# One-hot chunks moved within the half, and one look-up table gathered in the last two halves

## The chip, the cores and the metric

The kernel runs on one core of a Trainium2 chip. The metric is device time in microseconds (us) of one execution. The core's engines run side by side and are ordered by semaphores alone: PE (matmul), DVE (vector), ACT (scalar), POOL (here: gathers by indirect DMA) and SP (here: plain loads).

## The reference

A recommendation tower over 2048 samples: each has 26 ids, one for each of 26 tables of 128-wide rows, and a dense row of 128 numbers.

```python
e = stack([tbl_f[ids[:, f]] for f in range(26)], axis=1)      # 2048 x 26 x 128
sd = einsum('bfd,bd->bf', e, dense)                           # each row with the dense row
ss = einsum('bfd,bgd->bfg', e, e)                             # each row with each row
z = concatenate([dense, sd, ss[:, iu, ju]], axis=1)           # pairs f < g only
h = maximum(concatenate([z, dense], 1) @ W_top1 + b_top1, 0)  # 607 -> 512
h = maximum(h @ W_top2 + b_top2, 0)                           # 512 -> 256
y = h @ W_top3                                                # 256 -> 1
```

Eight tables have 1000 rows; the others have 1250, 12500 or, one of them, 125000.

## The kernel before

The batch goes through in 8 halves of 256 samples (`half(k, first)` on each engine), each with two tiles of 128 samples (t = 0, 1). A half's rows come in two ways.

Eighteen tables (`GATHERED`) are fetched by POOL (`gather(k, t)`, line 301), one indirect DMA for each table and tile into `emb`; PE transposes them into `turn_ps` (`turn`, line 348) in five groups of up to four tables, and ACT or DVE copies each group into `embT` (`turn_copy`). The index of the next half for tile t is copied by DVE (`stage_next(k, t)`, line 738) as soon as `turn(k, t)` is done, and POOL waits for that copy.

Eight tables of 1000 rows (`HOT`) stay in SBUF as a high and a low part and are looked up by matmul: DVE compares the half's ids with the row numbers (`one_hot`, line 750), eight chunks of 125 rows for each table, and PE multiplies (`hot` and `look_up`, line 328), 16 matmuls for each table. Three one-hot buffers (`UNITS = 3`) go round: tables 0 to 2 of the next half are made ahead during the present half (`one_hot_ahead`, 24 chunks), tables 3 to 7 within the half (`one_hot_again`), as PE sets the buffers free.

Then `gram(k, t)` (line 367) multiplies each group of four samples with itself into `dots_ps`, 8 banks for each tile, two of them in turn; DVE and ACT each drain half of a bank (`dots_out`, DVE's at line 725). Layers 1 to 3 and the transposes back (`back`, line 395; `pair`; `layer1`, `layer2`, both at line 423; `layer3`, line 476) work on the half before, q = k - 1, and stand between the present half's steps. The order of every engine's work is written out by hand. PE's, from half 1 on: look-ups 0 to 3, each followed by a `back`; look-up 4; `pair`; look-ups 5 to 7; `turn(k, 0)` in three parts with `layer1` between; `gram(k, 0)`; `turn(k, 1)` with `layer2` between; `gram(k, 1)`; `layer3`. After half 7 a tail does the last half's layers. DVE's order before:

```python
stage_next(k, 0)
...
    for i in range(2):
        h1_lo_out(q, i)
dve.wait_ge(s_cast[0], 16 * (k + 2))
dve.wait_ge(hot_done, NH * (k + 1))
...
dots_out(k, 0, ..., {b: (b - 4, 1) for b in range(4, GB)})
...
            one_hot_ahead(4, 4)
...
dots_out(k, 1, {}, {b: (8 + 2 * b, 2) for b in range(GB)})
```

The last argument of `dots_out` says after which bank how many chunks are made.

Of the kernel before, what the change touches and what calls it, by code (L numbers as in the profile page):

```python
# [24 lines left out]
BATCH, TABLES, D = 2048, 26, 128  # L25
# [27 lines left out]
NG, NH = len(GATHERED), len(HOT)  # L53
TGROUPS = [list(range(a, min(a + 4, NG))) for a in range(0, NG, 4)]
GR = len(TGROUPS)
GB = JT // 4
UNITS = 3
HB = (NH + 1) // 2
# [29 lines left out]
def build(nc, ids_tiles, ids_hot, dense_t, tables, w1_dense, w1_pairs, b1, w2, b2, w3, y):  # L88
# [4 lines left out]
    with ctx:  # L93
# [10 lines left out]
        dense_hi, dense_lo = sb("dense_hi", [D, HALF], f32r), sb("dense_lo", [D, HALF], f32r)  # L104
        emb = sb("emb", [128, 2, NG * D])
        embT = sb("embT", [D, 2, JT, SPG, ROWS])
# [102 lines left out]
        def _(sp):  # L209
# [57 lines left out]
            def load_next(k):  # L267

                sp.wait_ge(onehot_ready, NH * (k + 1))
                load_cast(1, k + 1)  # L270
                sp.wait_ge(dense_split, k + 1)
                load_dense(k + 1)
                sp.wait_ge(onehot_ready, NH * (k + 1) + UNITS)
                load_cast(0, k + 2)

# [10 lines left out]
        @block.gpsimd  # L286
        def _(pool):
            pool.iota(row_id_i[:, :], [[1, HOT_CH]], base=0, channel_multiplier=HOT_CH).then_inc(s_rowid, 1)
            pool.memset(ident[:, :], 0.0).then_inc(s_ident, 1)
            pool.wait_ge(s_ident, 1)  # L290
            pool.affine_select(out=ident[:, :], in_=ident[:, :], compare_op=ALU.not_equal, fill=1.0,
                               base=0, pattern=[[-1, 128]], channel_multiplier=1).then_inc(s_ident, 1)

            def gather(k, t):
                if k is not None:
                    pool.wait_ge(index_ready[t], k)
                else:
                    pool.wait_ge(s_index, 16)
                pool.nop(nofuse=True)
                for n, table in enumerate(GATHERED):  # L300
                    pool.indirect_dma_start(  # L301
                        emb[:, t, n * D:(n + 1) * D], None, tables[table],
                        bass.IndirectOffsetOnAxis(index[:, t, table:table + 1], 0)).then_inc(gathered[t], 16)

            for t in range(2):
                gather(None, t)
            for k in range(1, NHALF):
                for t in range(2):
                    gather(k, t)
# [3 lines left out]
        def _(pe):  # L313
            def hot(k, n, first):

                b = n // 2
                if n % 2 == 0:
                    pe.wait_ge(hot_in, HB * k + b + 1)
                if first:
                    pe.wait_ge(split_lo, n + 1)  # L320
                pe.wait_ge(onehot_ready, NH * k + n + 1)
                out = hot_ps[b % 2][:, (n % 2) * HALF:(n % 2 + 1) * HALF]
                look_up(out, hot_hi[:, n, :], hot_lo[:, n, :], n % UNITS).then_inc(hot_done, 1)

# [14 lines left out]
            def turn(k, t, first, last, opening=False):  # L339

                if first == 0:
                    pe.wait_ge(gathered[t], 16 * NG * (k + 1))
                for g in range(first, last):
                    u = t * GR + g
                    if u >= 2 or not opening:
                        turn_drained(k, u - 2)
                    for m, n in enumerate(TGROUPS[g]):
                        mm = nc.tensor.transpose(turn_ps[u % 2][:, m * 128:(m + 1) * 128],  # L348
                                                 emb[:, t, n * D:(n + 1) * D], ident[:, :])
                    mm.then_inc(turn_full, 1)  # L350
# [205 lines left out]
        def turn_copy(eng, copy, k, t, g):  # L556

            u = t * GR + g
            eng.wait_ge(turn_full, 2 * GR * k + u + 1)
            w = len(TGROUPS[g])  # L560
            v = turn_ps[u % 2][:, 0:w * 128].rearrange("d (f s j) -> d j s f", f=w, s=SPG)
            copy(rows(t, 1 + TGROUPS[g][0], w), v).then_inc(turned_v if TURNS[u] == "v" else turned_a, 1)

# [30 lines left out]
        def _(act):  # L594
# [7 lines left out]
            def hot_out(k, b):  # L602
                w = min(2, NH - 2 * b)
                act.wait_ge(hot_done, NH * k + 2 * b + w)
                for t in range(2):
                    v = hot_ps[b % 2][:, 0:w * HALF].rearrange("d (f t j s) -> d t j s f", f=w, t=2, j=JT)
                    out = copy(rows(t, 1 + NG + 2 * b, w), v[:, t])
                out.then_inc(hot_in, 1)
# [114 lines left out]
        def _(dve):  # L723
# [21 lines left out]

            def one_hot(n, chunks=range(HOT_CH)):

                ids = ids_cast[0:HOT_K, n * HALF:(n + 1) * HALF]
                for c in chunks:
                    out = nc.vector.tensor_scalar(onehot[0:HOT_K, n % UNITS, c, :], ids, row_id[0:HOT_K, c:c + 1], None,  # L750
                                                  ALU.is_equal)
                if c == HOT_CH - 1:
                    out.then_inc(onehot_ready, 1)

            def one_hot_again(k, n):
                dve.wait_ge(hot_done, NH * k + n - UNITS + 1)
                one_hot(n)

# [7 lines left out]
            def dots_out(k, t, between={}, ahead={}):  # L766

                for b in range(GB):
# [6 lines left out]
                    if b in ahead:  # L775
                        one_hot_ahead(*ahead[b])

            def one_hot_ahead(first, count):

                for i in range(first, first + count):  # L780
                    one_hot(i // HOT_CH, [i % HOT_CH])

# [18 lines left out]
            def half(k, first):  # L801
# [9 lines left out]
                if first:  # L811
                    split(TJ)
                    dve.wait_ge(s_ids, 16)
                stage_next(k, 0)
                if not first:
                    for i in range(2):
                        h1_lo_out(q, i)
                dve.wait_ge(s_cast[0], 16 * (k + 2))
                dve.wait_ge(hot_done, NH * (k + 1))
                if first:  # L820
                    split(TJ + 1)
                dots_out(k, 0, {3: lambda: split(TJ + 2)} if first else {2: lambda: h1_lo_out(q, 2), 3: lambda: h1_lo_out(q, 3)},
                         {b: (b - 4, 1) for b in range(4, GB)})
                if first:
# [121 lines left out]
```

## Time and profile before

| | |
|---|---|
| median of 3 runs | 420.53 us (419.52 to 424.26) |
| profiled execution | 420.72 us |
| its span, first to last instruction | 418.4 us |
| granted TensorE clock, mean | 0.988 |
| busy: PE, DVE, ACT, POOL | 384.3, 295.1, 194.7, 276.3 us |

The rows come from one profiled execution, whose span is 2.3 us shorter than its own time. Times in rows are us from the span's start. A busy PE is pipelined: its matmuls overlap in the rows, so starts are compared, not durations.

### The profile page before, as it was taken

To read this page: it belongs to the slowest core of one execution; us is meant where nothing else is said; L and a number is where in the kernel's file an instruction comes from. 1 tells how busy PE (TensorE), PEld (TensorE's weight loads), DVE (VectorE), ACT (ScalarE), POOL (GpSimd) and SP (SyncE) were. 2 spreads that over 40 slices of the span, in tenths; PEclk is the share of its full clock that TensorE was granted. 3 is DMA by queue.
4 is the path that set the end of the run, shared out by engine and by line. 5 is a ranking of instruction groups with operands and counts; after the bars stand their busy time and mean duration, and the time that the engine had idled before them with its cause. 6 is when DMAs were issued, how large, how long until landed. Compare 5 with 4: busy or idle time off the path is not lost.

```text
span 418.4 us, 8578 instructions
## 1 busy us (share of the span) xinstructions
PE 384.3 (92%) x3176; PEld 371.8 (89%) x3176; DVE 295.1 (71%) x935; ACT 194.7 (47%) x613; POOL 276.3 (66%) x295
## 2 busy tenths in 40 slices
PE   0658689999999999999999999999999999999987
PEld 0648679999899998999899998999899998999977
DVE  5996669908794479917796379926897279935763
ACT  3436434356433753456533653356432654346532
POOL 6777777777777777767777577757777577760000
PEclk9999969999999999999999999999999999999999
DMA  7984423232233123232223122331233121330010
GB/s 213 261 250 140 168 66 90 62 109 52 65 94 114 51 71 89 53 112 57 67 90 117 42 63 66 82 108 45 71 89 112 46 64 53 94 115 1 14 40 1
DMA packets 16720, 36.57 MB, mean 87 GB/s; under 512 B 6103, under 2 KB 8023, under 8 KB 16680
## 3 DMA queue, kind: packets, MB, share of 16 engines
q0 software_dynamic: 9216, 18.89, 17.1%
q1 hardware_dynamic: 7464, 17.15, 13.2%
q8 instruction: 25, 0.41, 0.4%
q14 instruction: 15, 0.12, 0.1%
HBM read 36.01 MB, written 0.01 MB: 86 GB/s over the span
## 4 chain that ended last, share of the span: by engine, by line
PE 73%; DVE 13%; POOL 8%; issue 4%; DMA 1%; ACT 0%; POOLq 0%
PE hot_ps L328 26%; PE dots_ps L367 16%; PE misc_ps L423 14%; POOL emb L301 8%; PE turn_ps L348 7%; DVE onehot L750 7%; DVE dots L725 6%; PE misc_ps L395 3%; PE misc_ps L476 1%; PE misc_ps L409 1%; PE misc_ps L417 1%; PE misc_ps L415 1%; DMA emb<-tbl,index 1%; PE hot_ps L423 1%; PE turn_ps L423 1%
## 5 line engine op out<-in xcount | busy, mean ns | idle before, releaser
L301 POOL DMA_INDIRECT emb<-tbl,index x288 | 275.5, 957 | 98.0 <-issue 84.5
L750 DVE TENSOR_SCALAR onehot<-ids_cast,row_id 125x256 fp32r<-125x256 int32 x536 | 171.6, 381 | 7.3 <-DMA ids_cast<-ids_hot 3.0
L328 PE MATMUL hot_ps<-onehot,hot_hi 125*128 125x256 f32 x512 | 130.5, 293 | 14.7 <-DVE hot_lo L729 14.7
L367 PE MATMUL dots_ps<-embT 128*122 128x104 f32 x1024 | 127.5, 277 | 8.3 <-DVE dots L725 3.2
L367 PEld LDWEIGHTS dots_ps<-embT 128*122 128x122 f32 x1024 | 118.0, 189 | 17.3 <-DVE dots L725 12.3
L328 PE MATMUL hot_ps<-onehot,hot_lo 125*128 125x256 f32 x512 | 126.1, 285 | 0.0
L328 PEld LDWEIGHTS hot_ps<-onehot,hot_hi 125*128 125x128 f32 x512 | 99.2, 194 | 15.4 <-issue 11.7
L328 PEld LDWEIGHTS hot_ps<-onehot,hot_lo 125*128 125x128 f32 x512 | 99.4, 194 | 0.0
L596 ACT ACTIVATE dots<-dots_ps 32x104 f32<-32x104 f32 (+1 forms) x256 | 63.8, 249 | 55.1 <-PE dots_ps L367 52.2
L725 DVE COPY dots<-dots_ps 32x104 f32<-32x104 f32 x256 | 65.5, 256 | 33.7 <-PE dots_ps L367 29.5
L596 ACT ACTIVATE embT<-turn_ps 128x512 f32<-128x512 f32 (+1 forms) x64 | 39.8, 656 | 26.9 <-PE turn_ps L348 26.7
L596 ACT ACTIVATE embT<-hot_ps 128x256 f32<-128x256 f32 x64 | 28.1, 520 | 50.2 <-PE hot_ps L328 50.2
L348 PE MATMUL turn_ps<-ident,emb 128*128 128x128 f32 x288 | 41.9, 284 | 7.0 <-DMA emb<-tbl,index 6.3
L348 PEld LDWEIGHTS turn_ps<-ident,emb 128*128 128x128 f32 x288 | 33.8, 146 | 9.3 <-DMA emb<-tbl,index 6.7
L725 DVE COPY index<-ids_sb 128x26 int32<-128x26 int32 x16 | 2.9, 181 | 53.2 <-PE turn_ps L348 52.7
L596 ACT ACTIVATE pairs_all<-misc_ps 64x16 f32<-64x16 f32 (+14 forms) x124 | 14.5, 215 | 29.9 <-PE misc_ps L395 29.9
L423 PE MATMUL misc_ps<-pairs_hi,w1p_hi 128*128 128x256 f32 (+1 forms) x84 | 23.7, 282 | 0.0
L423 PE MATMUL misc_ps<-pairs_lo,w1p_hi 128*128 128x256 f32 (+1 forms) x84 | 23.7, 282 | 0.0
L423 PE MATMUL misc_ps<-pairs_hi,w1p_lo 128*128 128x256 f32 (+1 forms) x84 | 23.5, 280 | 0.0
L729 DVE TENSOR_TENSOR h_lo<-h,h_hi 128x256 fp32r<-128x256 f32 x32 | 13.0, 425 | 9.5 <-ACT h_hi L596 9.0
L632 ACT ACTIVATE h<-misc_ps,b1s 128x256 f32<-128x256 f32 x28 | 11.8, 472 | 13.7 <-PE misc_ps L423 13.7
L423 PE MATMUL misc_ps<-h_hi,w_hi 128*128 128x256 f32 x56 | 17.5, 313 | 0.0
(105 smaller groups left out, 342.2 us busy)
## 6 DMA issues: line engine op xcount, KB each, us to landing
ids_cast<-ids_hot SPq DMA_DIRECT2D x9, 640.0 KB
emb<-tbl,index POOLq DMA_INDIRECT x288
ids_cast<-ids_hot SPq DMA_DIRECT2D x9, 384.0 KB, 3.7
dots<-tbl SPq DMA_DIRECT2D x3, 448.0 KB
pairs_all<-tbl SPq DMA_DIRECT2D x3, 448.0 KB
dense<-dense_t SPq DMA_DIRECT2D x9, 128.0 KB, 2.0
h<-tbl SPq DMA_DIRECT2D x2, 448.0 KB
h<-w SPq DMA_DIRECT2D x1, 512.0 KB
```

Source lines behind the costliest of these rows:

```text
L301: pool.indirect_dma_start(emb[:, t, n * D:(n + 1) * D], None, tables[table], bass.IndirectOffsetOnAxis(index[:, t, table:table + 1], 0)).t ...
L328: mm = nc.tensor.matmul(out, part[:, c * D:(c + 1) * D], onehot[0:HOT_K, unit, c, :], start=(c == 0 and part is high), stop=(c == HOT_CH - ...
L348: mm = nc.tensor.transpose(turn_ps[u % 2][:, m * 128:(m + 1) * 128], emb[:, t, n * D:(n + 1) * D], ident[:, :])
L367: mm = nc.tensor.matmul(out[:, :, 0:COLS], group.rearrange("d s r -> d (s r)")[:, 1:PACKED + 1], group[:, :, 0:COLS], start=True, stop=True)
L395: mm = nc.tensor.transpose(ps[:, m * 128:m * 128 + PACKED], dots[0:PACKED, 2 * cp:2 * cp + 2, :].rearrange("p c g -> p (c g)"), ident[0:PA ...
L409: mm = nc.tensor.transpose(ps[:, s * 128:(s + 1) * 128], pairs[:, s, 0:128], ident[:, :])
L423: mm = nc.tensor.matmul(out, w, x, start=start and n == 0, stop=stop and n == len(terms) - 1)
L596: return nc.scalar.activation(out, in_, ACT.Copy)
L632: out = nc.scalar.activation(h1[:, m * HALF:(m + 1) * HALF], misc_ps[(LAYER1 + i) % 2][:, m % 2 * HALF:(m % 2 + 1) * HALF], ACT.Relu, bias ...
L725: return nc.vector.tensor_copy(out, in_)
L729: return nc.vector.tensor_tensor(out, full, high, ALU.subtract)
L750: out = nc.vector.tensor_scalar(onehot[0:HOT_K, n % UNITS, c, :], ids, row_id[0:HOT_K, c:c + 1], None, ALU.is_equal)
```

## The change

DVE makes the chunks of the next half's tables 0 to 2 at other places of the half. From half 1 on, the wait for the ids and the last look-up moves ahead of `stage_next(k, 0)`; eight chunks come right behind it, four after the two `h1_lo_out`, four beside banks 4 to 7 of `gram(k, 0)`, four between the turn copies, and four beside banks 1, 3, 5 and 7 of `gram(k, 1)`. In half 0 it is four beside `gram(0, 0)`, twelve between the turn copies and eight beside `gram(0, 1)`, one for each bank. Half 7 makes none, and SP's load of ids for a half that doesn't exist is left out.

In halves 6 and 7 (`EXTRA`) the first look-up table is gathered like the others: 19 indirect DMAs for each tile, a last turn group of three tables, and no chunks and no look-up for table 0. Semaphore counts are made up for by steps of two.

```diff
+EXTRA = (0, 0, 0, 0, 0, 0, 1, 1)
+NG_MAX = NG + max(EXTRA)
+def row_groups(k):
+    count = NG + EXTRA[k]
+    return [list(range(a, min(a + 4, count))) for a in range(0, count, 4)]
+def gathers_through(k):
+    return 16 * sum(NG + EXTRA[i] for i in range(k + 1))
...
-                sp.wait_ge(onehot_ready, NH * (k + 1) + UNITS)
-                load_cast(0, k + 2)
+                if k + 1 < NHALF:
+                    sp.wait_ge(onehot_ready, NH * (k + 1) + UNITS)
+                    load_cast(0, k + 2)
...
-                for n, table in enumerate(GATHERED):
+                for n, table in enumerate(ORDER[:NG + EXTRA[k]]):
...
             def hot(k, n, first):
+                if n < EXTRA[k]:
+                    return
...
-                    pe.wait_ge(gathered[t], 16 * NG * (k + 1))
+                    pe.wait_ge(gathered[t], gathers_through(k))
...
-                    for m, n in enumerate(TGROUPS[g]):
+                    for m, n in enumerate(row_groups(k)[g]):
...
             def one_hot_again(k, n):
-                dve.wait_ge(hot_done, NH * k + n - UNITS + 1)
-                one_hot(n)
+                before = n - UNITS
+                dve.wait_ge(hot_done, NH * k + (before + 1 if before >= EXTRA[k] else 0))
+                one_hot(k, n)
...
-            def one_hot_ahead(first, count):
-                for i in range(first, first + count):
-                    one_hot(i // HOT_CH, [i % HOT_CH])
+            def one_hot_ahead(k, first, count):
+                if k + 1 < NHALF:
+                    for i in range(first, first + count):
+                        one_hot(k + 1, i // HOT_CH, [i % HOT_CH])
...
-                stage_next(k, 0)
-                if not first:
-                    for i in range(2):
-                        h1_lo_out(q, i)
+                    stage_next(k, 0)
                 dve.wait_ge(s_cast[0], 16 * (k + 2))
                 dve.wait_ge(hot_done, NH * (k + 1))
                 if first:
                     split(TJ + 1)
-                dots_out(k, 0, {3: lambda: split(TJ + 2)} if first else {2: lambda: h1_lo_out(q, 2), 3: lambda: h1_lo_out(q, 3)},
-                         {b: (b - 4, 1) for b in range(4, GB)})
+                    dots_out(k, 0, {3: lambda: split(TJ + 2)}, {b: (b - 4, 1) for b in range(4, GB)})
+                else:
+                    one_hot_ahead(k, 0, 8)
+                    stage_next(k, 0)
+                    for i in range(2):
+                        h1_lo_out(q, i)
+                    one_hot_ahead(k, 8, 4)
+                    dots_out(k, 0, {2: lambda: h1_lo_out(q, 2), 3: lambda: h1_lo_out(q, 3)},
+                             {b: (8 + b, 1) for b in range(4, GB)})
...
-                            one_hot_ahead(4, 4)
+                            one_hot_ahead(k, *((4, 12) if first else (16, 4)))
...
-                dots_out(k, 1, {}, {b: (8 + 2 * b, 2) for b in range(GB)})
+                dots_out(k, 1, {}, {b: (16 + b, 1) for b in range(GB)} if first else {b: (20 + b // 2, 1) for b in range(1, GB, 2)})
```

## Rows read from the trace of the kernel before

**Rows 1.** The page's first part: busy time, share and instructions of each engine

```profile
PE 384.3 (92%) x3176; PEld 371.8 (89%) x3176; DVE 295.1 (71%) x935; ACT 194.7 (47%) x613; POOL 276.3 (66%) x295
```

**Rows 2.** Chain of waits, in order of time: start us, us, what

```profile
49.28 3.11 DMA emb<-tbl,index
...
57.05 3.62 PE dots_ps L367 x16
...
67.42 1.93 PE hot_ps L328 x16
...
228.90 0.88 PE turn_ps L348 x8
...
332.15 2.65 PE dots_ps L367 x24
...
339.56 0.87 PE turn_ps L348 x8
...
344.65 0.85 PE dots_ps L367 x8
...
346.08 0.62 DVE onehot L750 x2
...
353.34 0.81 PE misc_ps L476 x8
...
356.16 0.42 PE misc_ps L395 x4
...
366.51 5.76 PE hot_ps L328 x48
...
387.34 0.87 PE turn_ps L348 x8
```

**Rows 3.** Timeline of DVE: start, us, what; brackets: idle before it, releaser

```profile
54.18 1.27 DVE L750 TENSOR_SCALAR onehot<-ids_cast,row_id 125x256 fp32r<-125x256 int32 x4
...
212.83 12.34 DVE L750 TENSOR_SCALAR onehot<-ids_cast,row_id 125x256 fp32r<-125x256 int32 x40 [0.20 <-PE hot_ps L328]
...
233.76 0.18 DVE L725 COPY index<-ids_sb 128x26 int32<-128x26 int32 x1 [7.66 <-PE turn_ps L348]
...
237.55 0.53 DVE L725 COPY dots<-dots_ps 32x104 f32<-32x104 f32 x2 [1.58 <-PE dots_ps L367]
...
241.84 0.35 DVE L750 TENSOR_SCALAR onehot<-ids_cast,row_id 125x256 fp32r<-125x256 int32 x1
242.20 0.53 DVE L725 COPY dots<-dots_ps 32x104 f32<-32x104 f32 x2
...
355.51 0.47 DVE L725 COPY embT<-dense 128x128 f32<-128x128 f32 x2
```

**Rows 4.** Windows: stretch, busy (x) of PE, PEld, DVE, ACT, POOL; clock, DMA, GB/s

```profile
54.00:55.00 1.00, 1.00 (x5) 1.00 (x6) 1.00 (x5) 0.00 (x0) 0.72 (x1) 0.50 0.24 66
...
60.50:61.00 0.50, 0.50 (x6) 0.50 (x6) 0.30 (x2) 0.30 (x2) 0.34 (x1) 0.94 0.00 0
```

**Rows 5.** Timeline of POOL, one gather in each row

```profile
48.03 0.95 POOL L301 DMA_INDIRECT emb<-tbl,index  x1 [0.30 <-issue]
...
213.21 1.05 POOL L301 DMA_INDIRECT emb<-tbl,index  x1 [0.30 <-issue]
...
282.50 0.95 POOL L301 DMA_INDIRECT emb<-tbl,index  x1 [2.92 <-DVE index L725]
...
330.29 0.95 POOL L301 DMA_INDIRECT emb<-tbl,index  x1 [2.92 <-DVE index L725]
...
374.21 0.94 POOL L301 DMA_INDIRECT emb<-tbl,index  x1 [0.30 <-issue]
```

**Rows 6.** Timeline of PE at the end of half 7

```profile
392.25 8.67 PE L367 MATMUL dots_ps<-embT 128*122 128x104 f32 x64
400.76 0.97 PE L476 MATMUL misc_ps<-w3s,h 128*128 128x1 f32 x8
...
403.24 1.02 PE L395 MATMUL misc_ps<-ident,dots 122*128 122x122 f32 x8 [1.51 <-DVE ys L725]
```

More of the change, by code:

```diff
@@ L53 @@
 NG, NH = len(GATHERED), len(HOT)
-TGROUPS = [list(range(a, min(a + 4, NG))) for a in range(0, NG, 4)]
+EXTRA = (0, 0, 0, 0, 0, 0, 1, 1)
[5 more added lines that the diff above has]
+    return 16 * sum(NG + EXTRA[i] for i in range(k + 1))
+TGROUPS = row_groups(0)
 GR = len(TGROUPS)
 GB = JT // 4
+assert all(len(row_groups(k)) == GR for k in range(NHALF))
 UNITS = 3
@@ L104, in build @@
         dense_hi, dense_lo = sb("dense_hi", [D, HALF], f32r), sb("dense_lo", [D, HALF], f32r)
-        emb = sb("emb", [128, 2, NG * D])
+        emb = sb("emb", [128, 2, NG_MAX * D])
         embT = sb("embT", [D, 2, JT, SPG, ROWS])
@@ L280, in _ @@
             sp.wait_ge(s_out, 16)
-            sp.wait_ge(s_cast[0], 16 * (NHALF + 2))
+            sp.wait_ge(s_cast[0], 16 * (NHALF + 1))
             sp.wait_ge(s_cast[1], 16 * (NHALF + 1))
@@ L294, in gather @@
             def gather(k, t):
-                if k is not None:
+                if k:
                     pool.wait_ge(index_ready[t], k)
@@ L305, in _ @@
             for t in range(2):
-                gather(None, t)
+                gather(0, t)
             for k in range(1, NHALF):
@@ L314, in hot @@
             def hot(k, n, first):
+                if n < EXTRA[k]:
+                    return
                 b = n // 2
-                if n % 2 == 0:
+                if n % 2 == 0 or n == EXTRA[k]:
                     pe.wait_ge(hot_in, HB * k + b + 1)
@@ L322, in hot @@
                 out = hot_ps[b % 2][:, (n % 2) * HALF:(n % 2 + 1) * HALF]
-                look_up(out, hot_hi[:, n, :], hot_lo[:, n, :], n % UNITS).then_inc(hot_done, 1)
+                look_up(out, hot_hi[:, n, :], hot_lo[:, n, :], n % UNITS)\
+                    .then_inc(hot_done, 1 + (EXTRA[k] if n == EXTRA[k] else 0))
             def look_up(out, high, low, unit):
@@ L559, in turn_copy @@
             eng.wait_ge(turn_full, 2 * GR * k + u + 1)
-            w = len(TGROUPS[g])
+            w = len(row_groups(k)[g])
             v = turn_ps[u % 2][:, 0:w * 128].rearrange("d (f s j) -> d j s f", f=w, s=SPG)
@@ L602, in hot_out @@
             def hot_out(k, b):
-                w = min(2, NH - 2 * b)
-                act.wait_ge(hot_done, NH * k + 2 * b + w)
+                a, w = max(2 * b, EXTRA[k]), min(2 * b + 2, NH) - max(2 * b, EXTRA[k])
+                act.wait_ge(hot_done, NH * k + a + w)
                 for t in range(2):
-                    v = hot_ps[b % 2][:, 0:w * HALF].rearrange("d (f t j s) -> d t j s f", f=w, t=2, j=JT)
-                    out = copy(rows(t, 1 + NG + 2 * b, w), v[:, t])
+                    v = hot_ps[b % 2][:, (a - 2 * b) * HALF:(a - 2 * b + w) * HALF]\
+                        .rearrange("d (f t j s) -> d t j s f", f=w, t=2, j=JT)
+                    out = copy(rows(t, 1 + NG + a, w), v[:, t])
                 out.then_inc(hot_in, 1)
@@ L744, in stage_next, with one_hot @@
                 stage(t, 2 * k + t + 2)
-            def one_hot(n, chunks=range(HOT_CH)):
+            def one_hot(k, n, chunks=range(HOT_CH)):
+                if n < EXTRA[k]:
+                    return
                 ids = ids_cast[0:HOT_K, n * HALF:(n + 1) * HALF]
@@ L752, in one_hot @@
                 if c == HOT_CH - 1:
-                    out.then_inc(onehot_ready, 1)
+                    out.then_inc(onehot_ready, 1 + (EXTRA[k] if n == EXTRA[k] else 0))
             def one_hot_again(k, n):
-                dve.wait_ge(hot_done, NH * k + n - UNITS + 1)
-                one_hot(n)
+                before = n - UNITS
+                dve.wait_ge(hot_done, NH * k + (before + 1 if before >= EXTRA[k] else 0))
+                one_hot(k, n)
             def dense_rows(k):
@@ L775, in dots_out @@
                     if b in ahead:
-                        one_hot_ahead(*ahead[b])
-            def one_hot_ahead(first, count):
-                for i in range(first, first + count):
-                    one_hot(i // HOT_CH, [i % HOT_CH])
+                        one_hot_ahead(k, *ahead[b])
+            def one_hot_ahead(k, first, count):
+                if k + 1 < NHALF:
+                    for i in range(first, first + count):
+                        one_hot(k + 1, i // HOT_CH, [i % HOT_CH])
             def pair_lo(q, i):
@@ L857, in _ @@
                 dve.wait_ge(s_cast_first if n == 0 else s_cast[0], 16)
-                one_hot(n)
+                one_hot(0, n)
                 split(n)
```

## The prediction, made before the changed kernel had run

> **What bounds the kernel now.** I read the engine totals first: PE is busy for 384.3 of 418.4 us, DVE for 71%, POOL for 66% [rows 1]. So the chain of waits came next, half by half, for the places where it leaves PE. From half 1 on it hardly does: it runs through look-ups, turns and layers on PE. The reader is to see one exception, which returns in every half. `gram(6, 0)` lasts from 332.15 to 339.56, 7.41 us; `gram(6, 1)`, which has the same 64 matmul records, lasts from 344.65 to 353.34, 8.69 us, and the chain goes through DVE inside it [rows 2].
>
> DVE's timeline says why. Beside `gram(k, 1)` each bank costs DVE two drains (0.53 us) and two one-hot chunks (0.62 us and more) [rows 2, 3], some 1.2 us with the gaps, while PE fills a bank in 7.41 / 8 = 0.93 us. Beside `gram(k, 0)` with one chunk (0.53 + 0.35 us) [rows 3] DVE keeps up, at 0.92 us. Earlier in the half DVE stands idle: 7.66 us ahead of the copy of the next index, 1.58 us ahead of the first drain of `gram(k, 0)` [rows 3].
>
> POOL waits once per half for that index, 2.92 us of which 0.30 are its usual gap, and the starts behind that wait lie 330.29 - 282.50 = 47.8 us apart, which is the length of a half. Else it issues a gather every (374.21 - 330.29) / 35 = 1.255 us [rows 5], 45.2 us for 36. So POOL follows PE with a lead of 2.6 us per half. Only in half 0 does PE wait for rows.
>
> **The change part by part.** The sum goes against the profiled execution, 420.72 us (span 418.4 and 2.3 around it); the median of the runs shown is 420.53, the same for this purpose. About 1% (4.2 us) is what a measurement of this kernel can tell from no change.
>
> *Chunks out of `gram(k, 1)`, halves 1 to 6.* Sixteen chunks beside eight banks become four, one beside every second bank. DVE then needs at most 0.92 us where PE needs 0.93, as in `gram(k, 0)`, so I expect 7.41 us there too: 8.69 - 7.41 = 1.28 us saved per half, 6 x 1.28 = 7.7 us. ACT's two drains per bank already keep up in `gram(k, 0)`. Part of it comes back only if another engine is late there; the lower bound I take is half, 3.8 us.
>
> *Where those chunks go.* Eight now stand on DVE ahead of `stage_next(k, 0)`, behind a wait for the last look-up. In a burst a chunk takes 12.34 / 40 = 0.31 us [rows 3], so eight take 2.5 us. In half 4 the look-ups end at 228.90 [rows 2], so the chunks end at 231.4, and the index is copied at 233.76 [rows 3]: the hole holds them. Queued behind them are the index copy, for which POOL waits, and two rests of h1; neither moves. Four more stand after those rests: 1.27 us [rows 3] in a hole of 1.58. If the first hole were gone, POOL's lead would shrink by up to 2.5 us; if the second, PE would lose up to 1.3 us per half. I take nothing.
>
> *Half 0.* Here the group of chunks between DVE's two turn copies grows from 4 to 12. Four take 1.27 us [rows 3], so the second copy, and `gram(0, 1)` which waits for it, come 8 x 0.30 = 2.4 us later: the gram starts at 59.45, not 57.05. Nothing covers this, as PE has no layer work in half 0. In return DVE no longer holds the gram, and the clock decides. In rows: PE waits until its gathers land at 52.4 [rows 2]; the granted clock stands at 0.50 (1.2 GHz) from 54 us and is back at 2.4 GHz only after 60.5 [rows 4], 3.5 us into the gram, whose first sixteen records take 3.62 us, 0.226 each [rows 2]. At the high level they take 7.41 / 64 = 0.116. With the same 3.5 us at the low level: 15.5 records, then 48.5 x 0.116 = 5.6 us, end at 59.45 + 3.5 + 5.6 = 68.55 instead of 67.42 [rows 2], a loss of 1.1 us. Bounds: all at the high level ends at 66.9, a gain of 0.6; all at the low level 59.45 + 64 x 0.226 = 73.9, a loss of 6.5. I take +1.1, as the row of this very gram shows a clock that came back while it ran.
> The Trainium skill (TensorE: Matmul & The Clock Gate, Part 1) says that the throttled state is the default and that activity releases it. The trace agrees: 0.50 around the sparse turns, 0.94 and more once the gram has run. By that rule alone the longer idle stretch speaks against this edit, with a price up to the upper bound above.
>
> *`gram(7, 1)` and the end.* Half 7 makes no chunks ahead any more. Its gram goes from 400.76 - 392.25 = 8.51 [rows 6] to 7.41: 1.1 us. Then PE waits 1.51 us for the copy of `ys` [rows 6], which DVE reaches only after its drains and chunks. Without these the copy starts when layer 3 is done (400.76 + 0.97 = 401.73) and takes about 0.16; PE followed it by 0.24 us, so it starts at about 402.15 instead of 403.24 [rows 6]: 1.1 us. The load of ids that SP issued in half 7 for no user goes too; nothing waited for it.
>
> *One table more gathered, halves 6 and 7.* PE loses sixteen look-up matmuls, 5.76 / 3 = 1.92 us, and gains two transposes; eight take 0.87 us, so 0.11 each [rows 2]. Net 1.7 us per half, 3.4 in all. ACT's copy of the last turn group grows from two tables to three, beside layer work on PE. New on the path: the transposes of `back(q, 0)` come straight after layer 3 and need the last drains, which the first look-up used to cover. A drain takes 0.53 us [rows 3] and layer 3 lasts 0.81 [rows 2], so nothing is exposed; up to 0.5 us per half if that cover is short. DVE, after layer 3, copies `ys` and the dense rows (0.47 us [rows 3]) and starts forty chunks some 0.85 us into the half: ready at 0.85 + 12.34 = 13.2. PE wants the last table at 366.51 + 2 x 1.92 - 356.16 = 14.2 [rows 2]. One us of cover.
> POOL gains four gathers, 5.0 us, and this eats its lead. The index for half 6 comes at 282.50 + 1.1 - 4 x 1.28 = 278.5; 38 gathers take 47.7 us, so half 7's begin at 326.2, behind their index (330.29 + 1.1 - 6.4 - 1.8 = 323.2): POOL no longer waits there. The last starts 37 x 1.255 later and ends at 373.6. Landing took 3.4 us after POOL's end in the one row that shows it, of half 0 (48.98 to 52.39) [rows 2, 5]: 377.0. PE asks for it at 387.34 + 1.1 - 7.7 - 1.7 - 1.8 = 377.2. So the cover is 0.2 us; I take no wait, and 1 us as its bound above.
> The Trainium skill (DMA: Bandwidth & Descriptors, Anatomy of one DMA) puts the fixed cost of a transfer of this path at about 2.0 us; the row here shows 3.4. By the page the cover would be 1.6 us (an estimate from its figure), with the same sum.
>
> **Sum.** -7.7 + 1.1 - 1.1 - 1.1 - 3.4 = -12.2; 420.7 - 12.2 = 408.5 us.
>
> **The rivals.**
> *Half 0's clock stays low (0.10).* PE stands idle for longer, so the gram may run at 1.2 GHz to its end. For it: the clock stayed at 0.50 while the turns ran; against it: it rose inside the gram. 5.4 us more, 413.9.
> *`gram(k, 1)` gains only half (0.10).* ACT takes DVE's place, as layer 2's output stands ahead of its drains there; against it: `gram(k, 0)` with the same drains runs at 7.41. 3.8 + 0.6 more, 412.9.
> *The last gather is late (0.14).* The cover is 0.2 us in a sum of eight terms, and a faster PE makes it worse, as POOL is fixed. 1 to 3 us: 409.5 to 411.5.
> *The chunks don't fit (0.04).* If ids or look-ups come late, the index copy is late by up to 2.5 us and POOL's chain with it, as it has no slack at the end: 411.0. The chunks would then be spread in name only.
> *The gathers stretch (0.02), slower than before.* DVE's chunks now run beside other gathers. If every gather had to wait out one chunk, it would take 1.255 + 0.31 = 1.57 us and POOL would set the end: 3.5 + 292 x 1.57 + 3.4 + 29 (from that turn to the end, 418.4 - 387.34 less 2.1) = 494 us. It decides from 1.31 us per gather, where that sum passes 418.4. Against it: the ten gathers beside the burst of forty chunks took 0.94 to 0.95 us, but for one of 1.05 [rows 5].
> The Trainium skill (SBUF — State Buffer, Who interferes with whom) states such a lock between GpSimd and DVE in its 2-port mode; the 1.05 us is all that could be its trace here.
>
> **How the numbers follow.** The forecast has 0.60, likeliest value 408.5, from 406.8 (half 0 at its gain) to 410. To hold 8 in 10 the range takes in the late gather, the chunks that don't fit and the near parts of the next two cases, and leaves out the low clock to the end, the whole halving and the stretch: 406.3 to 412.3. All but the stretch and mixtures of two losses lie below 416.5: faster 0.94, same 0.04, slower 0.02.
>
> **What would show it.** In the new trace: `gram(k, 1)` at 7.4 us in halves 1 to 7; the index copy and the first drain of `gram(k, 0)` at their old distance from the half's start; `gram(0, 1)` starting 2.4 us later, and its clock; halves 6 and 7 shorter by 1.7 us on top; POOL without a wait between halves 6 and 7; PE's first turn of tile 1 in half 7 close behind the last landing. The prediction is wrong if those grams stay above 8 us, if half 0 ends after 70 us, or if PE waits over 1 us for rows in half 7.

## The result

The changed kernel takes 407.06 us, median of 4 runs (405.61 to 407.62), the kernel before in the same session 420.02 us: a ratio of 0.9667, 95% interval 0.9595 to 0.9740. That is 406.0 us by the ratio and 405.61 us in the profiled execution, against 408.5 us forecast with 406.3 as the lower end: faster, as predicted, and by more. The interval is 403.0 to 409.1 us, so the time alone would leave the forecast standing; where the miss lies is read from the traces.

The engine totals of the changed kernel, beside [rows 1]:

```profile
span 403.7 us, 8485 instructions
...
PE 373.7 (93%) x3148; PEld 368.0 (91%) x3148; DVE 281.5 (70%) x895; ACT 193.9 (48%) x613; POOL 279.6 (69%) x299
```

PE has lost 28 instructions and DVE 40; PE is busy 10.6 us less and DVE 13.6, POOL 3.3 more. The span fell by 14.7 us. To find where, I took the starts of PE's phases in both timelines and subtracted (halves count from 0):

| stretch of PE | before, us | after, us | difference | forecast |
|---|---|---|---|---|
| half 0, to the first look-up of half 1 | | | +0.98 | +1.1 |
| `gram(k, 1)`, k = 1 to 6, each | 8.69 to 8.75 | 6.99 to 7.19 | -9.83 in all | -7.7 |
| `gram(7, 1)` | 8.51 | 6.99 | -1.52 | -1.1 |
| layer 3 to the tail's `back` | 2.48 | 1.42 | -1.06 | -1.1 |
| halves 6 and 7, look-ups and turns | | | -3.48 | -3.4 |
| tail | 15.16 | 15.43 | +0.27 | |
| `gram(k, 0)`, each | 7.41 | 7.39 to 7.40 | 0 | 0 |

The other terms came out within 0.3 us of the forecast. The grams gave 2.5 us more (-11.35 in place of -8.8), and that is the whole miss.

The chain of waits of the changed kernel in half 5 shows it beside [rows 2] (start us, us, what):

```profile
278.80 2.62 PE dots_ps L386 x24
281.42 0.12 issue
281.54 4.66 PE dots_ps L386 x40
...
291.28 7.00 PE dots_ps L386 x64
```

`gram(5, 1)`, the last row, runs its 64 records in 7.00 us without a break, 0.109 us each. `gram(5, 0)` runs 24 records at the same pace, breaks off, and does the other 40 at 0.117. So 7.4 us is not PE's pace: something holds `gram(k, 0)` back.

DVE's timeline, beside [rows 3]:

```profile
225.16 2.40 DVE L772 TENSOR_SCALAR onehot<-ids_cast,row_id 125x256 fp32r<-125x256 int32 x8 [2.91 <-PE hot_ps L347]
229.91 0.18 DVE L745 COPY index<-ids_sb 128x26 int32<-128x26 int32 x1 [2.35 <-PE turn_ps L367]
...
232.03 1.39 DVE L772 TENSOR_SCALAR onehot<-ids_cast,row_id 125x256 fp32r<-125x256 int32 x4
233.60 0.53 DVE L745 COPY dots<-dots_ps 32x104 f32<-32x104 f32 x2 [0.18 <-PE dots_ps L386]
...
293.00 0.53 DVE L745 COPY dots<-dots_ps 32x104 f32<-32x104 f32 x2 [0.33 <-PE dots_ps L386]
293.56 0.35 DVE L772 TENSOR_SCALAR onehot<-ids_cast,row_id 125x256 fp32r<-125x256 int32 x1
...
387.86 0.16 DVE L745 COPY ys<-misc_ps 128x2 f32<-128x2 f32 x1 [0.28 <-PE misc_ps L495]
```

The first four rows are from half 4, as those of [rows 3]. The eight chunks fill the first hole up to 2.35 us ahead of the index copy, and the copy stands 2.65 us ahead of the start of `gram(4, 0)` (229.91 to 232.56), as before (233.76 to 236.41). In halves 5 and 6 these eight fall away, as they would belong to table 0 of a half that gathers it. The hole ahead of the first drain of `gram(4, 0)` shrank from 1.58 us [rows 3] to 0.18. A drain beside `gram(5, 1)` now waits 0.33 us for PE where PE waited before, and the copy of `ys` waits for layer 3 alone.

PE's timeline and its clock in half 0, beside [rows 2, 4], and PE at the end, beside [rows 6]. First PE (start, us, what; brackets: idle before it and releaser):

```profile
59.23 9.17 PE L386 MATMUL dots_ps<-embT 128*122 128x104 f32 x64 [3.65 <-DVE embT L745]
...
374.66 1.03 PE L367 MATMUL turn_ps<-ident,emb 128*128 128x128 f32 x8
...
386.85 0.97 PE L495 MATMUL misc_ps<-w3s,h 128*128 128x1 f32 x8
388.27 1.02 PE L414 MATMUL misc_ps<-ident,dots 122*128 122x122 f32 x8 [0.45 <-DVE ys L745]
```

Then the windows of half 0 (busy of PE, PEld, DVE, ACT, POOL; granted clock, DMA share, GB/s):

```profile
58.00:60.00 2.00, 0.77 (x4) 0.77 (x4) 1.93 (x6) 0.00 (x0) 1.70 (x2) 0.81 0.29 66
60.00:62.00 2.00, 2.00 (x11) 2.00 (x11) 0.74 (x4) 0.50 (x2) 1.39 (x3) 0.50 0.32 98
62.00:64.00 2.00, 2.00 (x18) 2.00 (x16) 1.23 (x5) 0.77 (x4) 1.52 (x2) 0.83 0.28 66
```

The gram starts at 59.23, after 3.65 us of idle PE; the clock falls to 0.50 (1.2 GHz) as it begins and is back inside it.

POOL's timeline, beside [rows 5]:

```profile
277.04 0.94 POOL L317 DMA_INDIRECT emb<-tbl,index  x1 [1.43 <-DVE index L745]
...
371.35 0.95 POOL L317 DMA_INDIRECT emb<-tbl,index  x1 [0.30 <-issue]
```

Its wait ahead of half 6's gathers is down from 2.92 to 1.43 us, and ahead of half 7's there is none. The last gather ends at 372.30; PE turns those rows at 374.66 without a wait.

### The profile page after: what moved, and what is told of

It reads as the page before. It is cut to its first block, busy times and chain, and to the rows that moved or that the text cites. A ratio compares the mean times of both kernels' runs of the same rounds, so it can differ in the third digit from the quotient of the medians.

```text
span 403.7 us, 8485 instructions
## 1 busy us (share of the span) xinstructions
PE 373.7 (93%) x3148; PEld 368.0 (91%) x3148; DVE 281.5 (70%) x895; ACT 193.9 (48%) x613; POOL 279.6 (69%) x299
## 4 chain that ended last, share of the span: by engine, by line
PE 86%; DVE 7%; DMA 3%; issue 2%; SPq 1%; ACT 1%; DVEq 0%
PE dots_ps L386 28%; PE hot_ps L347 26%; PE misc_ps L442 15%; PE turn_ps L367 7%; DVE onehot L772 4%; DMA h<-tbl 3%; PE misc_ps L414 3%; PE misc_ps L495 2%; DVE hot_lo L749 1%; PE misc_ps L428 1%; PE misc_ps L436 1%; PE misc_ps L434 1%; PE hot_ps L442 1%; PE turn_ps L442 1%; PE dots_ps L442 1%
## 5 line engine op out<-in xcount | busy, mean ns | idle before, releaser
L317 POOL DMA_INDIRECT emb<-tbl,index x292 | 278.9, 955 | 91.8 <-issue 86.4
L772 DVE TENSOR_SCALAR onehot<-ids_cast,row_id 125x256 fp32r<-125x256 int32 x496 | 158.7, 384 | 22.4 <-PE hot_ps L347 17.0
L347 PE MATMUL hot_ps<-onehot,hot_hi 125*128 125x256 f32 x496 | 127.8, 296 | 14.4 <-DVE hot_lo L749 14.2
L386 PE MATMUL dots_ps<-embT 128*122 128x104 f32 x1024 | 120.8, 277 | 8.5 <-DVE embT L745 3.7
L347 PE MATMUL hot_ps<-onehot,hot_lo 125*128 125x256 f32 x496 | 123.7, 287 | 0.0
L347 PEld LDWEIGHTS hot_ps<-onehot,hot_hi 125*128 125x128 f32 x496 | 97.3, 196 | 15.1 <-issue 12.3
L347 PEld LDWEIGHTS hot_ps<-onehot,hot_lo 125*128 125x128 f32 x496 | 97.6, 197 | 0.0
L615 ACT ACTIVATE embT<-hot_ps 128x256 f32<-128x256 f32 (+1 forms) x64 | 27.3, 508 | 49.5 <-PE hot_ps L347 49.5
L615 ACT ACTIVATE embT<-turn_ps 128x512 f32<-128x512 f32 (+2 forms) x64 | 40.1, 664 | 21.8 <-PE turn_ps L367 21.6
L367 PE MATMUL turn_ps<-ident,emb 128*128 128x128 f32 x292 | 40.3, 274 | 3.8 <-DMA emb<-tbl,index 2.5
```

The lines of the kernel that those rows point to most:

```text
L317: pool.indirect_dma_start(emb[:, t, n * D:(n + 1) * D], None, tables[table], bass.IndirectOffsetOnAxis(index[:, t, table:table + 1], 0)).t ...
L347: mm = nc.tensor.matmul(out, part[:, c * D:(c + 1) * D], onehot[0:HOT_K, unit, c, :], start=(c == 0 and part is high), stop=(c == HOT_CH - ...
L386: mm = nc.tensor.matmul(out[:, :, 0:COLS], group.rearrange("d s r -> d (s r)")[:, 1:PACKED + 1], group[:, :, 0:COLS], start=True, stop=True)
L615: return nc.scalar.activation(out, in_, ACT.Copy)
```

## The experiments

In each diff only what matters stands. Times are medians; ratios are to the kernel before on the same chip. Grams are differences of PE's starts, as above.

**1. The spreading alone.**

```diff
-EXTRA = (0, 0, 0, 0, 0, 0, 1, 1)
+EXTRA = (0, 0, 0, 0, 0, 0, 0, 0)
```

> The changed kernel with all eight halves at 18 gathered and 8 looked-up tables: the moved chunks alone. My theory: gram(k, 1) is at PE's own pace, about 7.0 us, as soon as DVE has at most one chunk beside every second bank, whatever the tables do; so gram(1..7, 1) 7.0 to 7.2 us, half 0 about 1 us longer than before, halves 6 and 7 back to 26.6 us from layer 3 to gram(k, 0), and a time 3.5 us above the changed kernel: about 410.5. Rival: the pace of 7.0 needs the lighter halves 6 and 7 or their gathers; then gram(k, 1) stands at 7.4 and the time near 413.

Measured: 409.64 us, ratio 0.9735 (0.9668 to 0.9802). `gram(k, 1)` takes 6.99 to 7.00 us in halves 1 to 7, and from layer 3 to `gram(k, 0)` it is 26.6 us in every half, as before. So the grams' gain belongs to the chunks that were moved (in half 7: left out), not to the gathers.

**2. The nineteenth gather alone**, in the kernel before: `EXTRA` with its groups and counts, chunks at their old places.

> The kernel before with the table swap of halves 6 and 7 alone; chunks at their old places, half 7's useless ones kept. My theory: the swap is worth 1.75 us per half on PE, apart from everything else: 3.5 us less than before, about 416.5; gram(k, 1) stays at 8.7 us in all halves; POOL does not wait between halves 6 and 7, PE waits for no rows. Rival: part of the 3.5 us came only with the moved chunks (DVE too late for the look-ups of the shorter half): under 2.5 us, with PE waits for one-hots in halves 6 and 7.

Measured: 419.09 us, ratio 0.9954 (0.9918 to 0.9990). Halves 6 and 7 go from 26.61 to 25.5 us between layer 3 and `gram(k, 0)`, 1.1 us each in place of the 1.87 of the changed kernel. PE's timeline behind `gram(5, 1)`:

```profile
306.29 0.97 PE L494 MATMUL misc_ps<-w3s,h 128*128 128x1 f32 x8
307.85 0.64 PE L413 MATMUL misc_ps<-ident,dots 122*128 122x122 f32 x4 [0.59 <-DVE dots L744]
```

And DVE's at the same time:

```profile
306.58 0.68 DVE L771 TENSOR_SCALAR onehot<-ids_cast,row_id 125x256 fp32r<-125x256 int32 x2
307.27 0.52 DVE L744 COPY dots<-dots_ps 32x104 f32<-32x104 f32 x2
```

With the first look-up gone, `back` follows layer 3 at once and waits for drains that stand behind chunks. Spreading takes this wait away, so by the traces the two parts together gain some 1.5 us more than their sum; the intervals of the totals are too wide to show it.

**3. Only half 7's needless chunks left out**, in the kernel before.

```diff
-                for i in range(first, first + count):
-                    one_hot(i // HOT_CH, [i % HOT_CH])
+                if k + 1 < NHALF:
+                    for i in range(first, first + count):
+                        one_hot(k + 1, i // HOT_CH, [i % HOT_CH])
```

> The kernel before, with only half 7's 24 chunks ahead (and SP's load for them) left out. My theory: gram(7, 1) from 8.51 to 7.0 us and the wait of PE for ys from 1.51 to 0.45 us: 2.6 us less than before, about 417.4. By the prediction's own terms: 7.41 us and 2.2 us, about 417.8. Rival: gram(7, 1) stays above 8 us as ACT or PE's banks hold it, and under 1.5 us is gained.

Measured: 417.09 us, ratio 0.9920 (0.9885 to 0.9954), 3.3 us; `gram(7, 1)` 7.00 us. This gram runs with no chunk near it, and takes what those of the changed kernel take: 7.0 us is PE's own pace. The windows of its half 0, which has the order of the kernel before:

```profile
54.00:56.00 2.00, 1.08 (x9) 0.63 (x7) 1.93 (x7) 1.27 (x3) 1.56 (x2) 1.00 0.21 53
56.00:58.00 2.00, 2.00 (x18) 1.91 (x18) 1.39 (x5) 0.94 (x4) 1.70 (x2) 1.00 0.38 115
```

Here the clock stayed at 1.00, where [rows 4] shows 0.50, and half 0 ended at 64.83 us against 67.2.

**4. What holds `gram(k, 0)`: DVE?** No chunk beside it (its four stand behind the next index copy), and the two rests of h1 later.

```diff
-                    dots_out(k, 0, {2: lambda: h1_lo_out(q, 2), 3: lambda: h1_lo_out(q, 3)},
-                             {b: (8 + b, 1) for b in range(4, GB)})
+                    dots_out(k, 0, {4: lambda: h1_lo_out(q, 2), 6: lambda: h1_lo_out(q, 3)})
```

> The changed kernel with DVE's side of gram(k, 0) cleared: the two rests of h1 ahead of banks 4 and 6 instead of 2 and 3, its four chunks behind the index copy of tile 1; ACT as in the changed kernel. Theory DVE (the rests hold gram(k, 0) at 7.40): 7.0 to 7.1 us. Theory both (ACT's 0.63 us ahead of bank 1 and DVE's rests each cost a part, as moving ACT's alone gave 7.25 to 7.52): 7.15 to 7.35. Theory PE: 7.40.

Measured: 407.35 us (one run); `gram(k, 0)` 7.40 or 7.41 us in halves 1 to 7. So what DVE does beside it is not what holds it at 7.4.

**5. Or ACT?** In the changed kernel, ACT's timeline beside `gram(7, 0)`:

```profile
368.33 0.51 ACT L615 ACTIVATE dots<-dots_ps 32x104 f32<-32x104 f32 x2
368.86 0.63 ACT L615 ACTIVATE h_hi<-h 128x512 fp32r<-128x512 f32 x1
369.51 1.08 ACT L615 ACTIVATE dots<-dots_ps 32x104 f32<-32x104 f32 x4
371.27 0.51 ACT L615 ACTIVATE dots<-dots_ps 32x104 f32<-32x104 f32 x2 [0.68 <-PE dots_ps L386]
371.81 0.42 ACT L615 ACTIVATE dense_hi<-dense 128x256 fp32r<-128x256 f32 x1
372.25 0.51 ACT L615 ACTIVATE dots<-dots_ps 32x104 f32<-32x104 f32 x2
```

The high part of h1 (0.63 us) stands between the drains of banks 0 and 1, so banks 1 and 2 are drained back to back, four drains in 1.08 us; bank 1's are done at about 370.05. With two banks in turn, bank 3 needs it then: PE started at 367.27, and three banks at 7.0 / 8 us later it is 369.9, plus the lag from one engine to the other. That is where the chain breaks off after 24 records. `dense_hi` (0.42 us) does the same to bank 4, by less: PE's records 24 and 25 of this gram start 0.39 us apart, 48 and 49 0.17 us, where 0.11 is the pace. A first try moved `dense_hi` behind the next turn copy and the high part to one bank later:

```diff
-                dots_out(k, 0, {1: lambda: first or layer1_hi(q, 1), 3: lambda: first and split(TJ + 2),
-                                4: lambda: dense_hi_out(k)})
-                turn_out(k, 1, 0, GR)
+                dots_out(k, 0, {2: lambda: first or layer1_hi(q, 1), 3: lambda: first and split(TJ + 2)})
+                turn_out(k, 1, 0, 1)
+                dense_hi_out(k)
+                turn_out(k, 1, 1, GR)
```

> The changed kernel with ACT's extra work moved within or out of gram(k, 0): the second h1 high part from ahead of bank 1 to ahead of bank 2 (DVE's rests one bank later each), the dense high part from ahead of bank 4 to behind the first turn copy of tile 1. Theory ACT (what keeps gram(k, 0) at 7.40 instead of 7.0 us is ACT's late drains of banks 1 and 4): 7.0 to 7.15 us, 0.25 to 0.4 us less in seven halves, about 404.5 to 405.5. Theory DVE (its two rests of 0.42 us each ahead of drains): still 7.35 or more, within 0.5 us of the changed kernel. Theory PE (tile 0's grams are simply slower): 7.40.

Measured: 405.94 us, ratio 0.9637 (0.9566 to 0.9708); `gram(k, 0)` 7.25 to 7.52 us. ACT's timeline of half 5 says why it was not enough:

```profile
281.26 0.51 ACT L615 ACTIVATE dots<-dots_ps 32x104 f32<-32x104 f32 x2 [0.32 <-PE dots_ps L386]
281.79 0.63 ACT L615 ACTIVATE h_hi<-h 128x512 fp32r<-128x512 f32 x1
282.44 1.10 ACT L615 ACTIVATE dots<-dots_ps 32x104 f32<-32x104 f32 x4
```

The 0.63 us still stand between two drains. In halves 3 and 5 (7.52 us) a second break follows a chunk on DVE that took 0.58 us in place of 0.35. The deciding run took both jobs out: DVE copies the high part, ahead of bank 2, and its chunks stand as in experiment 4.

```diff
+            def h1_hi_out(q):
+                dve.wait_ge(misc_a, DRAINS.count("a") * q + drained_before(LAYER1 + 2)[1] + 1)
+                copy(h1_hi[:, 2 * HALF:], h1[:, 2 * HALF:]).then_inc(h1_hi_ready, 1)
...
-                    dots_out(k, 0, {2: lambda: h1_lo_out(q, 2), 3: lambda: h1_lo_out(q, 3)},
-                             {b: (8 + b, 1) for b in range(4, GB)})
+                    dots_out(k, 0, {2: lambda: h1_hi_out(q), 4: lambda: h1_lo_out(q, 2), 6: lambda: h1_lo_out(q, 3)})
```

> The changed kernel with both jobs of ScalarE taken out of gram(k,0): the last 1,024 columns of the first layer's high part are copied by VectorE ahead of bank 2 in place of ScalarE ahead of bank 1, and the high part of the dense features is made by ScalarE behind the first copy of the turn that follows. VectorE's rests stand ahead of banks 4 and 6. Theory (TensorE's own pace is 0.874 us a bank, and whatever work stands on ScalarE between its evictions slows the gram): gram(k,0) of halves 1 to 7 falls from 7.40 to 7.0 to 7.05 us. Rival (ScalarE's jobs are not the cause): it stays at 7.25 or more. The total gains less than 7 x 0.37 = 2.6 us, because with two swapped halves the last gather then comes late: TensorE waits 0.5 to 1.5 us for rows ahead of turn(7,1). 404.5 to 406 us by the theory, 405.5 to 407 by the rival.

Measured: 405.58 us, ratio 0.9635 (0.9592 to 0.9678); `gram(k, 0)` 7.06 to 7.29 us in halves 1 to 6, mean 7.14. ACT's timeline in its half 7:

```profile
367.94 0.51 ACT L615 ACTIVATE dots<-dots_ps 32x104 f32<-32x104 f32 x2
368.76 0.51 ACT L615 ACTIVATE dots<-dots_ps 32x104 f32<-32x104 f32 x2 [0.32 <-PE dots_ps L386]
369.70 0.51 ACT L615 ACTIVATE dots<-dots_ps 32x104 f32<-32x104 f32 x2 [0.42 <-PE dots_ps L386]
```

PE's timeline there:

```profile
366.88 7.24 PE L386 MATMUL dots_ps<-embT 128*122 128x104 f32 x64
374.45 1.09 PE L367 MATMUL turn_ps<-ident,emb 128*128 128x128 f32 x8 [0.33 <-DMA emb<-tbl,index]
```

ACT now waits for PE ahead of the drains of banks 1 and 2. PE's last row also shows the next limit: PE waits 0.33 us for the last gathered rows.

What is left above 7.0 us depends on DVE's copy of the high part, which now stands between two drains of its own. DVE's timeline in half 2 (`gram(2, 0)` 7.28 us) and half 5 (7.06):

```profile
143.43 0.67 DVE L746 CAST h_hi<-h 128x512 fp32r<-128x512 f32 x1
144.13 1.08 DVE L746 COPY dots<-dots_ps 32x104 f32<-32x104 f32 x4
...
281.26 0.46 DVE L746 CAST h_hi<-h 128x512 fp32r<-128x512 f32 x1
281.75 0.53 DVE L746 COPY dots<-dots_ps 32x104 f32<-32x104 f32 x2
```

The four kernels with this copy on DVE (this one, the second of experiment 8 and both of experiment 9) have 28 such grams. In eight the copy took 0.67 or 0.68 us, and these last 7.27 to 7.29 us; in the other twenty it took 0.43 to 0.49 us, and these last 7.05 to 7.09 (without waits for rows behind them). So the length of one job between the drains of two banks decides what the gram costs, on either engine, and of the 0.39 us that `gram(k, 0)` lay above 7.0 at least 0.30 were ACT's two jobs. In all eight, POOL was 0.51 or 0.52 us into a gather when the copy began, and the copy ended 0.25 us after that gather. POOL's row for half 2:

```profile
142.91 0.94 POOL L317 DMA_INDIRECT emb<-tbl,index  x1 [0.30 <-issue]
```

In four of the twenty a gather had begun 0.49 to 0.51 us before; there the copy took 0.43 us and the gather 1.04 to 1.06. That the two hold each other up is not shown: no run moves the one against the other.

**6. How near POOL is: half 0 earlier.** Eight of half 0's chunks stand ahead of its first drains in place of between the turn copies.

```diff
                 if first:
+                    one_hot_ahead(k, 0, 8)
                     split(TJ + 1)
...
-                            one_hot_ahead(k, *((4, 12) if first else (16, 4)))
+                            one_hot_ahead(k, *((12, 4) if first else (16, 4)))
```

> The changed kernel with half 0's twelve chunks between the turn copies cut back to four; eight are made earlier, while DVE waits for a weight of layer 1 ahead of gram(0, 0). Theory POOL next: gram(0, 1) starts 2.4 us or more earlier against turn(0, 1) and half 0 ends 2.4 to 4 us earlier, but POOL, which in the changed kernel issues gathers from 3.5 to 372.3 us with only 1.1 us of wait, cannot follow: PE waits 1 to 2.8 us for rows ahead of turn(7, 1), and about 1.2 us of the time is gained, near 405.9. Rival: the rows of half 7 land with cover to spare, the whole of half 0's gain arrives at the end: 404.6 or less, no wait in half 7. Second rival: the chunks in half 0 cost nothing and the start of gram(0, 1) does not move.

Measured: 405.53 us, ratio 0.9656 (0.9612 to 0.9700). Half 0 ended at 64.81 us, 3.4 earlier, yet the total hardly moved. PE's timeline in half 7:

```profile
373.01 1.35 PE L367 MATMUL turn_ps<-ident,emb 128*128 128x128 f32 x8 [1.85 <-DMA emb<-tbl,index]
```

POOL's last gather:

```profile
370.52 0.94 POOL L317 DMA_INDIRECT emb<-tbl,index  x1 [0.30 <-issue]
```

The windows around that turn:

```profile
372.00:374.00 2.00, 0.99 (x8) 1.00 (x9) 0.00 (x0) 0.30 (x1) 0.00 (x0) 0.93 0.13 33
374.00:376.00 2.00, 2.00 (x11) 2.00 (x10) 1.02 (x2) 0.43 (x1) 0.00 (x0) 0.50 0.04 8
```

PE waits 1.85 us for the last rows, and behind that the granted clock falls: the stretch from this turn to `gram(7, 1)` takes 6.77 us in place of 5.20. Together 3.4 us, all that half 0 had given.

**7. A third half with nineteen gathers.**

```diff
-EXTRA = (0, 0, 0, 0, 0, 0, 1, 1)
+EXTRA = (0, 0, 0, 0, 0, 1, 1, 1)
```

> The changed kernel with nineteen gathered and seven looked up in the last three halves instead of two. It measures how near the last gather is to the bound. POOL's last gather ends at about 373.7 (372.3 plus two gathers less the 1.1 us it waited), PE asks for it 1.75 us earlier, at 372.9. If landing takes 2.0 to 2.3 us after POOL's end (the most that the changed kernel's trace allows): PE waits 2.8 to 3.2 us ahead of turn(7, 1), and the time is 1.0 to 1.4 us above the changed kernel, 408.1 to 408.5. Rival: landing takes the 3.4 us of the row in half 0: 2.4 us above. Second rival: there was cover, no wait, 1.75 us faster: 405.3.

Measured: 407.81 us, ratio 0.9696 (0.9651 to 0.9740). PE's timeline in half 7:

```profile
377.06 1.09 PE L367 MATMUL turn_ps<-ident,emb 128*128 128x128 f32 x8 [2.57 <-DMA emb<-tbl,index]
```

The window around it:

```profile
376.00:378.00 2.00, 0.94 (x9) 0.94 (x10) 0.00 (x0) 0.24 (x1) 0.00 (x0) 1.00 0.12 33
```

The third swap is given back as a wait of 2.57 us, and here the clock stayed at 1.00.

**8. The parts put together.** Half 0's early chunks, experiment 5's first edit of ACT, experiment 4's DVE, and the nineteenth gather in half 7 only, so that POOL has room.

```diff
-EXTRA = (0, 0, 0, 0, 0, 0, 1, 1)
+EXTRA = (0, 0, 0, 0, 0, 0, 0, 1)
```

> All that the runs point to: half 0's chunks early, ACT's and DVE's extra work both moved off the drains of gram(k, 0), and nineteen gathered only in half 7, so that POOL has 2.5 us less to issue. Theory: gram(k, 0) 7.0 to 7.15 us in seven halves (2 us less), half 0 ends 2.4 us or more earlier, half 6 1.75 us longer than in the changed kernel, no wait for rows: 403 to 404.5. Rival: POOL still bounds the end (last gather ends at about 368.7, lands at 371, PE asks earlier): a wait ahead of turn(7, 1) and 405 or more.

Measured: 403.08 us (402.06 to 404.93, 6 runs), ratio 0.9584 (0.9552 to 0.9616); `gram(k, 0)` 7.25 us in every half, with one break, behind ACT's 0.63 us; no wait in half 7. With the high part moved to DVE as well:

> The kernel that gave 403.08 us (half 0's chunks partly early, the swap in half 7 alone, ScalarE's dense high part moved), and the same move of the first layer's high part to VectorE. Theory: gram(k,0) 7.25 -> 7.0 to 7.05 in seven halves, 1.4 to 1.75 us less, 401.3 to 401.7 us; no wait for rows in half 7, as the last gather has 3.7 us of cover there before this and some 2.0 us after it. Rival: 7.25 stays and 403.1 us.

Measured: 402.56 us (401.25 to 405.01, 6 runs), ratio 0.9570 (0.9531 to 0.9608). `gram(k, 0)` is 7.06 to 7.10 us in halves 1 to 5, and 7.29 and 7.28 in 6 and 7, where DVE's copy took 0.68 and 0.67 us: 0.85 us less over the seven, half of what I expected, and the totals alone do not separate the two. Its median is the lowest of the study.

**9. The same with no nineteenth gather, and with two halves of it.**

> The same without any eighth gathered table: eight tables looked up in every half. Theory (the swap is worth one lookup of TensorE, 1.7 to 1.9 us a half, when the chunks are made elsewhere): 1.7 to 1.9 us slower than with the swap in half 7 alone, 403.1 to 403.5. Rival (VectorE's and POOL's extra work eats it): within 0.5 us of it.

Measured: 405.44 us, ratio 0.9627 (0.9581 to 0.9674). From layer 3 to `gram(7, 0)` it is 26.60 us in place of 24.75: the swap is worth 1.85 us there. The medians differ by 2.9, and their intervals are too wide to make more of it.

> The same with the swap in halves 6 and 7, as the change has it. Theory: POOL sets the end of half 7. TensorE asks for the last rows 1.9 us earlier than with one swap and the last gather is issued 1.2 us later, so with some 2.0 us of cover before there is a wait of 0.8 to 1.5 us ahead of turn(7,1), and the second swap is worth 0.4 to 1.1 us in place of 1.87: 400.4 to 401.2 us, unless the wait lets TensorE's granted clock fall, as it did behind the 1.85 us wait of the kernel with half 0's chunks early; then 402 to 403. Rival (the landing is covered): 399.6 us and no wait.

Measured: 407.03 us, ratio 0.9680 (0.9638 to 0.9722): 4.5 us slower than with one swap. PE's timeline in half 7:

```profile
362.68 7.22 PE L386 MATMUL dots_ps<-embT 128*122 128x104 f32 x64
373.49 1.97 PE L367 MATMUL turn_ps<-ident,emb 128*128 128x128 f32 x8 [3.58 <-DMA emb<-tbl,index]
```

POOL's last gather:

```profile
370.97 0.94 POOL L317 DMA_INDIRECT emb<-tbl,index  x1 [0.30 <-issue]
```

The windows around that turn:

```profile
372.00:374.00 2.00, 0.51 (x3) 0.51 (x4) 0.00 (x0) 0.00 (x0) 0.00 (x0) 0.59 0.11 33
374.00:376.00 2.00, 2.00 (x11) 2.00 (x10) 0.50 (x1) 0.99 (x2) 0.00 (x0) 0.50 0.04 8
```

I had expected a wait of 0.8 to 1.5 us. It was 3.58, as half 0 of this execution ended at 63.08 us, 3.2 earlier than with one swap (66.29), and POOL's end doesn't follow PE's start: POOL waits for no index any more. PE also waited 0.70 us for rows ahead of `turn(1, 1)` and 0.84 ahead of `turn(6, 1)`. The low clock then made the turns of tile 1 last 7.68 us in place of 5.2.

## Why the prediction came out too slow

**Chunks out of `gram(k, 1)`: right mechanism, wrong size.** The step that failed is "DVE then needs at most 0.92 us where PE needs 0.93, as in `gram(k, 0)`, so I expect 7.41 us there too", and with it "from 8.51 to 7.41" in half 7. It took the faster of two grams as PE's own pace. Measured: 7.0 us in the changed kernel, in experiment 1 and, with no chunk anywhere near, in experiment 3; experiments 4 and 5 show that `gram(k, 0)` is itself held back, by ACT's two extra jobs. The terms were -9.83 and -1.52 in place of -7.7 and -1.1. The rows had it: in the chain, 24 records of `gram(6, 0)` took 2.65 us before the first break [rows 2], 0.110 each or 7.07 us for 64; the other 40, in the next row of that chain, took 0.117 each:

```profile
334.90 4.66 PE dots_ps L367 x40
```

With 7.07 the sum would have been 420.7 - 9.7 + 1.1 - 1.4 - 1.1 - 3.4 = 406.2. The sentence "ACT's two drains per bank already keep up in `gram(k, 0)`" was the same error, unnoticed.

**Where the chunks go: right.** The index copy and the first drain stand behind the holes that were named, with 2.35 us left of the first in half 4 (2.36 by the prediction's numbers) and 0.18 of the second (0.31). POOL's lead shrank only by what the faster half took.

**Half 0: +0.98 against +1.1, but partly luck.** The start of the gram (59.23, forecast 59.45) follows from DVE's order: it is 59.23 to 60.43 in the six kernels with the new order of half 0 (the changed one and experiments 1, 4, 5 and 7), 55.96 to 57.85 in the three with the old. The clock does not: the old order of half 0 ended at 64.83 in experiment 3, at 67.2 before and at 67.95 in experiment 2, the new one at 68.18 to 70.02. The sign holds in all of these; the size is one sample of a spread of some 3 us. The 67.42 of the sum is a row of the chain; in PE's timeline, from which the +0.98 is taken, that look-up starts at 67.20, so the forecast end of 68.55 means +1.35. The Trainium skill (TensorE: Matmul & The Clock Gate, Part 1) says that how many matmuls run slow at a kernel's start varies between runs of one kernel. The traces agree for this later stretch of half 0, with 0.50 [rows 4] and 1.00 (experiment 3) under the same order of work.

**The end and the swap: right**, -1.06 against -1.1 and -3.48 against -3.4. Experiment 2 shows the condition behind the second: alone, the swap gives 1.1 us a half, as its `back` waits for late drains. I had worked out that cover for the changed kernel only.

**The last gather: no wait, by two errors that cancel.** I had PE asking at 377.2 and the rows landing at 377.0, 3.4 us after POOL's end as in half 0. PE asked at 374.66 and POOL ended at 372.30, so with 3.4 us there would have been a wait of 1.0 us. But in the four kernels where PE waited for the last rows, it started 1.55 (experiment 6), 1.69 (7), 1.67 (5) and 1.58 us (9) after POOL's end. With about 1.6 the changed kernel has 0.8 us of cover left. The Trainium skill (DMA: Bandwidth & Descriptors, Anatomy of one DMA) puts the fixed cost at about 2.0 us; these rows are nearer to it than half 0's 3.4, and give less.

**The rivals.** That the clock stays low, that the gram gains only half, and that the chunks don't fit: none of these occurred in the changed kernel's profile; experiment 1's half 0 came nearest to the first, as its clock was back only after 66 us of a gram that lasted from 60.14 to 70.02. The rival of the late gather was next in line: it shows as soon as PE gains another microsecond or two (experiments 5, 6 and 9). The gathers did not stretch: a gather takes 0.955 us on average, against 0.957 before. The lock that the Trainium skill states (SBUF — State Buffer, Who interferes with whom) leaves no mark in that mean here; the copies of 0.67 and 0.68 us in experiment 5 may be one.

## What to carry to other kernels

A group of instructions that runs faster beside less work is still not the engine's own pace: take the pace from the longest stretch in which the chain stays on that engine, records by time, and ask what the breaks in it are. With two buffers in turn, a job between two drains costs as soon as it makes the drains of two buffers run back to back, though the engine is idle half of the time: here 0.43 to 0.49 us cost the gram at most 0.09, and 0.63 to 0.68 cost it 0.25 to 0.29. When work is moved from the engine that bounds to a steady one (here gathers on POOL), work out how much lead the steady one has left, since each later gain on the first engine comes off it: the second half with nineteen gathers cost 4.5 us once PE had become faster.

## What the runs showed of the hardware beside this

Experiment 3 and the kernel before have the same order in half 0, but the granted clock was 1.00 in one and 0.50 in the other. Behind an idle PE it fell in experiment 6 (1.85 us of waiting) and 9 (3.58 us), and not in experiment 7 (2.57 us): the length of the wait alone does not tell. The fall cost nearly as much again as the wait in one case, 1.6 us behind 1.85 (6.77 - 5.20), and two thirds of it in the other, 2.5 behind 3.58 (7.68 - 5.2). From POOL's end to PE's start on the last rows it took 1.55 to 1.69 us at the end of the kernel, and 3.4 us in half 0.
